# GpSimd applies mean and factor of both pre-norms, in place of VectorE

### Which function is being tuned?

```python
def _layernorm(x, axis=-1, eps=1e-05):
    m = jnp.mean(x, axis=axis, keepdims=True)
    v = jnp.var(x, axis=axis, keepdims=True)
    return (x - m) / jnp.sqrt(v + eps)
...
    h = jnp.maximum(_layernorm(x, axis=-1), 0.0)
    x = x + _L0_gnn_ref(h, adj, ...)
    h = jnp.maximum(_layernorm(x, axis=-1), 0.0)
    x = x + _L1_gnn_ref(h, adj, adj, ...)
    return x
```

### What was edited?

The two steps `LNXb` and `CNORM` leave VectorE's tables and its code. GpSimd runs the same operations right behind the power, inside `LNXp` and `CLp`, at the places where those stand in its own tables. All other entries of all tables keep their order. The loop's table of VectorE, before and after:

```diff
 VECTOR_ORDER = (
...
     (2, "N", 1, 1), (1, "G", 0, 1), (2, "CLa"), (1, "G", 0, 2), (3, "S", 8), (1, "H", 0, 0),
-    (2, "CNORM"),
     (1, "H", 0, 1), (3, "R", 7), (3, "A", 7), (1, "U", 0, 0), (3, "RS", 7), (2, "CT", 0), (2, "CT", 1), (3, "S", 9),
...
     (2, "S", 2), (1, "G", 1, 1), (2, "A", 2),
-    (0, "LNXb"),
     (1, "G", 1, 2), (2, "R", 1), (2, "S", 3), (2, "RS", 1),
...
 )
```

The code of the steps (the tables for the first and last graphs lose the same entries):

```diff
 # GpSimd
                 if kind == "LNXp":
                     pool.wait_ge(x_chain.sem, x_chain.at(g, 5))
                     pool.tensor_tensor(x_rstd[:, :], x_var[:, :], power[:, 1, :], ALU.pow)\
                         .then_inc(x_rstd_ready.sem, 1)
+                    pool.wait_ge(x_rstd_ready.sem, x_rstd_ready.at(g, 1))
+                    pool.sem_inc(passed, 1)
+                    for s in range(NB):
+                        pool.tensor_scalar(x_in[:, s, :], x_in[:, s, :], x_mv[:, s, 0:1], x_rstd[:, s:s + 1],
+                                           ALU.subtract, ALU.mult).then_inc(x_normed.sem, 1)
                 elif kind == "CLp":
                     pool.wait_ge(c_chain.sem, c_chain.at(g, 5))
                     pool.tensor_tensor(c_rstd[:, :], c_var[:, :], power[:, 1, :], ALU.pow)\
                         .then_inc(c_rstd_ready.sem, 1)
+
+                    if proj_full.due(g - 1, PROJ["CT", NB - 1] + 1):
+                        pool.wait_ge(proj_full.sem, proj_full.at(g - 1, PROJ["CT", NB - 1] + 1))
+                    pool.wait_ge(c_rstd_ready.sem, c_rstd_ready.at(g, 1))
+                    pool.sem_inc(passed, 1)
+                    for s in range(NB):
+                        pool.tensor_scalar(c_norm[:, s, :], x1[:, s, :], c_mv[:, s, 0:1], c_rstd[:, s:s + 1],
+                                           ALU.subtract, ALU.mult).then_inc(c_normed.sem, 1)
 # VectorE
-                elif kind == "LNXb":
-                    dve.wait_ge(x_rstd_ready.sem, x_rstd_ready.at(g, 1))
-                    for s in range(NB):
-                        dve.tensor_scalar(x_in[:, s, :], x_in[:, s, :], x_mv[:, s, 0:1], x_rstd[:, s:s + 1],
-                                          ALU.subtract, ALU.mult).then_inc(x_normed.sem, 1)
...
-                elif kind == "CNORM":
-
-                    if proj_full.due(g - 1, PROJ["CT", NB - 1] + 1):
-                        dve.wait_ge(proj_full.sem, proj_full.at(g - 1, PROJ["CT", NB - 1] + 1))
-                    dve.wait_ge(c_rstd_ready.sem, c_rstd_ready.at(g, 1))
-                    for s in range(NB):
-                        dve.tensor_scalar(c_norm[:, s, :], x1[:, s, :], c_mv[:, s, 0:1], c_rstd[:, s:s + 1],
-                                          ALU.subtract, ALU.mult).then_inc(c_normed.sem, 1)
```

### What does the profiler show before the change?

One profiled execution on the slowest core, in us unless ns is written; L12 is line 12 of the kernel. 1 busy time (PEld: TensorE's weight loads), 2 busy tenths in 40 slices (PEclk: granted clock), 3 DMA queues, 4 the chain that ended last, 5 costly groups with the idle time before them and its releaser, 6 DMA issues.

```text
span 1859.2 us, 48174 instructions
## 1 busy us (share of the span) xinstructions
PE 1832.0 (99%) x14158; PEld 1740.5 (94%) x14158; DVE 1631.7 (88%) x5290; ACT 1323.5 (71%) x3755; POOL 561.6 (30%) x841
## 2 busy tenths in 40 slices
PE   8999999999999999999999999999999999999987
PEld 8999999999999999999999999999999999999985
DVE  5788899999899999899999899999899999899875
ACT  4286776777777777777787777787677787677776
POOL 2323332333332333232333222333222333223210
PEclk9999999999999999999999999999999999999999
DMA  6122332222332222332222332222332222332221
GB/s 210 62 82 81 111 106 72 90 91 82 110 110 73 88 88 82 110 110 73 91 84 82 110 110 73 93 82 82 110 110 73 93 82 82 110 110 76 77 71 62
DMA packets 146006, 171.56 MB, mean 92 GB/s; under 512 B 9392, under 2 KB 132272, under 8 KB 145840
## 3 DMA queue, kind: packets, MB, share of 16 engines
q1 hardware_dynamic: 145968, 171.09, 27.8%
HBM read 57.80 MB, written 12.58 MB: 38 GB/s over the span
## 4 chain that ended last, share of the span: by engine, by line
PE 92%; DVE 3%; ACT 2%; issue 1%; DMA 1%; POOL 0%; SPq 0%; DVEq 0%; ACTq 0%
PE ps_bank L948 63%; PE ps_bank L1077 9%; PE ps_bank L1034 7%; PE ps_bank L1089 5%; PE ps_bank L1067 5%; PE ps_bank L992 2%; PE ps_bank L1041 1%; DMA prob_t<-in_w 1%; ACT prob L705 1%; ACT prob L714 1%; DVE neg_t L897 0%; ACT prob_t L725 0%; PE ps_bank L977 0%; DVE att L850 0%; DVE g_lo L832 0%
## 5 line engine op out<-in xcount | busy, mean ns | idle before, releaser
L714 ACT ACTIVATE prob<-prob,row_scale 128x256 f32<-128x256 f32 x768 | 343.9, 503 | 152.9 <-DVE row_scale L918 152.9
L705 ACT ACTIVATE prob<-neg_t,neg_max 128x256 f32<-128x256 f32 x768 | 382.8, 503 | 66.6 <-PE ps_bank L1077 38.8
L897 DVE CUSTOM_DVE_ANT_0 neg_t<-ps_bank,adj_c 128x256 f32<-128x256 f32 x768 | 292.3, 418 | 61.6 <-PE ps_bank L1067 45.2
L725 ACT ACTIVATE prob_t<-ps_bank 128x512 f32<-128x512 f32 x384 | 224.6, 596 | 92.2 <-PE ps_bank L1077 83.8
L905 DVE TENSOR_REDUCE any_t<-neg_t 128x2 f32<-128x512 f32 x384 | 258.4, 674 | 0.1
L1077 PE MATMUL ps_bank<-ident,prob 128*128 128x128 f32 x1536 | 216.5, 273 | 9.2 <-ACT prob L714 5.7
L608 POOL TENSOR_TENSOR h_lin_lo<-h_lin,h_lin_hi 128x384 fp32r<-128x384 f32 x128 | 122.2, 955 | 248.3 <-ACT h_lin_hi L678 248.3
L1077 PEld LDWEIGHTS ps_bank<-ident,prob 128*128 128x128 f32 x1536 | 178.6, 141 | 18.7 <-issue 7.2
L665 ACT ACTIVATE g_hi<-ps_bank 128x512 fp32r<-128x512 f32 x192 | 114.1, 594 | 99.6 <-PE ps_bank L948 99.6
L948 PE MATMUL ps_bank<-hT_hi,w_hi_left 128*128 128x256 f32 x576 | 167.4, 291 | 1.3 <-DVE hT_lo L759 1.0
L948 PE MATMUL ps_bank<-hT_hi,w_lo_left 128*128 128x256 f32 x576 | 161.1, 280 | 0.0
(11 more groups left out here) (126 smaller groups left out, 5766.7 us busy)
## 6 DMA issues: line engine op xcount, KB each, us to landing
qk_stack<-qk_parts SPq DMA_DIRECT2D x384, 256.0 KB, 2.6
x_in<-in_x SPq DMA_DIRECT2D x32, 384.0 KB, 3.1
x<-in_x SPq DMA_DIRECT2D x32, 384.0 KB, 3.1
out<-acc SPq DMA_DIRECT2D x32, 384.0 KB, 2.5
adj_tr<-in_adj_t SPq DMA_DIRECT2D x32, 256.0 KB, 2.7
adj_n<-in_adj SPq DMA_DIRECT2D x32, 256.0 KB, 2.9
adj_c<-in_adj SPq DMA_DIRECT2D x32, 256.0 KB, 2.8
weight_room<-in_w SPq DMA_DIRECT2D x4, 576.0 KB, 5.1
```

The source lines that it names most:

```text
L705: ins = act.activation(prob[:, k % PROB_BUFS, i, :], neg_t[:, k % 2, i, :], ACT.Exp, bias=neg_max[:, col:col + 1], scale=-1.0, accum_out=r ...
L714: ins = act.activation(prob[:, k % PROB_BUFS, i, :], prob[:, k % PROB_BUFS, i, :], ACT.Copy, scale=row_scale[:, col:col + 1])
L725: act.activation(prob_t[:, :, 2 * pr:2 * pr + 2, qb * P:(qb + 1) * P], banks[BANK[step]][:, :].rearrange("p (a b m) -> p a b m", a=NB, b=2 ...
L897: ins = dve.tensor_tensor_reduce(neg_t[:, k % 2, i, :], banks[BANK[step]][:, i * NODES:(i + 1) * NODES], adj_c[:, qb, :], -2.0, BIG, ALU.a ...
```

### How long did it take before?

| | |
|---|---|
| median of 3 runs | 1863.51 us (1860.72 to 1865.36) |
| the profiled execution: its own time, its span | 1860.95 us, 1859.2 us |
| busy: TensorE, VectorE, ScalarE, GpSimd | 1832.0, 1631.7, 1323.5, 561.6 us |
| the chain that ended last: TensorE, VectorE, ScalarE, GpSimd | 92%, 3%, 2%, 0% |
| VectorE applying the norms: x_in, c_norm | 64 and 64 operations, median 478 and 474 ns |
| GpSimd's powers of the two norms | 32 and 32 operations, mean 699 ns |

### What was expected?

TensorE was taken to bound the kernel. From 1863.5 us, start and end add about 0.5 to 1 us and freed VectorE slots return perhaps 0.5, a net of about 0.5: 1864 us, range 1859 to 1871.

### What happened to the run time?

New time over old: 1.0221, so slower.

The changed kernel took 1904.11 us (1901.71 to 1905.24, 4 runs) against 1862.39 us of the kernel before (4 runs): a ratio of 1.0221, 95% interval 1.0203 to 1.0238, or 42 us slower. The profiled execution took 1904.78 us, its span is 1903.1 us.

A forecast was written before the change was run, and what follows sets the result against it.

The forecast's parts named there:

- the price of one GpSimd operation: Attention norm on GpSimd: one normalising operation estimated at 0.95 us, from the 1.01 us of a subtraction of the same size.
- way to slower: GpSimd's one-input operation takes 1.6 us, second block at 961.3 us, TensorE stalls about 0.5 us per graph: 1880 us; slower 0.16.
- the moment of the second block: Attention norm: blocks ready near 959.0 and 960.0 us, the second about when VectorE delivered it; TensorE's transposes from about 960.3.
- the edges: Outside the loop, at the start and last graph: some 0.5 us lost per norm, together about 0.5 to 1 us added.
- relief of VectorE brings nothing in the loop: Steady loop: VectorE's two normalising steps, some 61 us over the run, lie off the deciding path; removing them buys nothing.
- freed slots: VectorE slots freed by moving the norms to GpSimd: perhaps 0.5 us given back.
- the input norm is harmless in the loop: Input norm on GpSimd: ready many microseconds ahead, its power running long before its transposes; GpSimd afterwards waits for a store.
- VectorE's idle tenth: Steady loop: VectorE has about a tenth of the 1444.00 us stretch free, while TensorE is busy throughout.

### Why was the prediction wrong?

The main cause of the outcome: GpSimd needs 1.65 us for a block of the attention norm where VectorE needed 0.47 us, so the second block reaches TensorE's transposes 0.95 us late in every graph, and the loop, which TensorE bounds, passes that on: 55.56 to 56.57 us a pass, 27 of the 44 us by which the profiled span grew. With only the input norm on GpSimd the pass was 55.55 us, with only the attention norm 56.56 us; with those transposes one step later in TensorE's order and all else as changed, TensorE's wait for the block fell from 0.80 to 0.37 us a pass and the kernel gained 12 to 13 us.

- **Failed: the price of one GpSimd operation.** The prediction took 0.95 us, from a subtraction of two tensors of the same size. The one-input operation with mean and factor took 1.65 us, more than the two-input one (0.95 us in the same trace). The nearer yardstick was the row of a one-input operation of 128 columns, 0.59 us, which the prediction used only for its way to slower: three times that is 1.8 us. It was no sure one: the same operation of the same size on the other adjacency tile (mask<-adj_n) took 0.30 us in the trace before, and three times that is 0.9 us. The Trainium skill ("GPSIMD Engine Reference", section "Engine selection") calls one-input operations on GpSimd roughly line-rate; by 1.65 against 0.47 us the measurement differs, and it decides.
- **Failed with it: the moment of the second block.** The prediction put it at 960.0 us with the transposes at about 960.7. Two operations of 1.65 us and 0.2 us of semaphore after the power put it near 961.6. The prediction's strongest way to slower named exactly this mechanism, and slower had a chance of 0.16; it charged 0.5 us a graph and got 1880 us, and the runs showed 1.0 us a pass.
- **Failed: the edges.** About 0.5 to 1 us was allowed for start and end. They cost 10.0 and 6.7 us. At the start the slower norms of the first graphs were seen only as lateness of their own. A power of GpSimd that TensorE's next transposes needed stood behind one of them: with the powers moved ahead of it the start was 5.0 us shorter. That the very first norm would hide behind the loading of the weights was right for the operands, which were ready 0.42 us later than before. But a fixed number of filler matmuls between the norm and the first product started 2.88 us later and took 9.59 instead of 8.20 us, so the first product came 3.4 us late. After its longer waits TensorE's granted clock was 0.50 for some microseconds, at the first norm and at the last. How the end's 6.7 us divide was not taken apart; 5.9 us of them came with the attention norm alone on GpSimd.
- **Held: relief of VectorE brings nothing in the loop.** VectorE lost 58 us of busy time. With the input norm alone moved, the pass stayed at 55.55 us. No gain from freed slots showed.
- **Held: the input norm is harmless in the loop.** In the changed kernel's trace one such norm ended near 951.7 us and its transposes began at 966.4.

VectorE's idle tenth was no free room in the other direction: when it had to wait 1.0 us for GpSimd in each pass to make the second block, its operation took 1.06 us, and the pass rose to 57.09 us.

### What carries over to other kernels?

Before work moves to a slower engine, take its price from a row of the same kind of operation on that engine, reckon with the longer one where two such rows differ (0.30 and 0.59 us here), and hold it against the time from the producer's end to the consumer's start, block by block; a mean busy share says nothing of that. Look also at what stands behind the moved work in the new engine's order, above all in the first and last rounds, where the slack of the loop is missing. And count idle time of a bounding TensorE there with what follows it, since in these traces its clock came back only some microseconds later. Filler work of a fixed length deserves the same look: put in to bridge a wait, it starts late with what stands ahead of it, and then holds up operands that are ready.

### What did the runs show of the hardware?

- On GpSimd a one-input operation with two per-partition scalars took 1652 ns for 128x384 float32, a two-input subtraction of that size 947 ns.
- VectorE's norm, 470 to 480 ns mostly, took 1058 ns in a run that gave the first block of that norm to GpSimd and left the second to VectorE, where a GpSimd subtraction had begun 0.17 us earlier: it ended 0.22 us after that one. The two seem to exclude each other. The Trainium skill ("SBUF — State Buffer", section "Who interferes with whom") says that GpSimd and an operation of VectorE in a mode with two ports block each other wholly; the trace fits that, except that less than the norm's 0.47 us was left behind the GpSimd operation, and no run here shows the mode.
- It depends on the operation: VectorE's row_scale took 0.83 us beside GpSimd's subtraction of two tensors in that run (from 995.74 us, beside 995.60 to 996.55), and 0.15 us beside GpSimd's one-input norm in the changed kernel (985.44 us).
- TensorE's clock fell to 0.50 at three places of the changed kernel: after waits of 1.96 and 1.08 us with 0.55 us of work between them, after one of 2.97 us, and within one of 2.16 us that had another of 0.82 us shortly ahead. It was 1.00 through waits of 0.8 us, one in each pass.
